# Single expert tiles spread among the whole ones, and routing steps moved between the bodies of the first attention stage

### What does this kernel compute?

```python
# layer 0: linear attention, 16 heads of 8; then top-1 routing over 8 experts, F = 512
Qf, Kf = elu(Q) + 1, elu(K) + 1
Kv, K1 = einsum('bhlm,bhln->bhmn', Kf, Vh), Kf.sum(2)
s = (einsum('bhlm,bhmn->bhln', Qf, Kv) / (einsum('bhlm,bhm->bhl', Qf, K1) + 1e-6)[..., None]) @ Wo
assign = argmax(xn @ centroids.T)
y = disp + relu(layernorm(disp) @ W1[e] + b1[e]) @ W2[e] + b2[e]
# layer 1: a chunked recurrence with decay, group norm and gate; then top-2 of 8 experts
routing = softmax(top_k(xn @ gate_w + gate_b, 2))
y = sum_e routing[:, e] * (gelu(xn @ w1[e] + b1[e]) @ w2[e] + b2[e])
```

### What was edited?

The nine single tiles no longer follow the whole ones: they stand at every fourth place in layer 0 and every eighth in layer 1, from place 7 on, so that the last tile of each layer is a single one. The tables are written through strided views. The loops over tiles are all unrolled, where before the middle of them was a hardware loop of four tiles. The single tiles' tables are made during tiles 1 to 3, not 1 to 4. In layer 0's attention `choose` and `count` of a pair stand together in an odd body, after `divide`, and wait for the logits of that body's own index plus four; its `slots` stand in the next even body, after `divide`; the last pair's `slots` one body earlier; `begins` and `tiles` in bodies 13 and 14 where both were in body 15. SyncE loads the weights of the first four tiles before it waits for the last sends, and all four tiles' rows before the barrier.

```diff
+FIRST_SINGLE, PERIOD = 7, (4, 8)
+RANKED = {3: 0, **{2 * p + 2: p for p in range(1, PAIRS - 1)}}
+def single(la, t):
+    n = t - FIRST_SINGLE
+    return n // PERIOD[la] if n >= 0 and n % PERIOD[la] == 0 else None
 def blocks(la, t):
-    return 1 if isinstance(t, int) and t >= WHOLE[la] else HALVES
+    return HALVES if single(la, t) is None else 1
+def of_singles(table, la):
+    n = PERIOD[la]
+    first = FIRST_SINGLE + 1 - n
+    return table[:, first:first + n * SINGLES].rearrange("p (a b) -> p a b", b=n)[:, :, n - 1]
+def of_whole(table, numbers, la):
+    n = PERIOD[la]
+    first = FIRST_SINGLE + 1 - n
+    pieces = [(table[:, 0:first], numbers[:, 0:first])] if first else []
+    return pieces + [(table[:, first:first + n * SINGLES].rearrange("p (a b) -> p a b", b=n)[:, :, 0:n - 1],
+                      numbers[:, first:first + (n - 1) * SINGLES].rearrange("p (a b) -> p a b", b=n - 1))]
...
-        def tile_rounds(eng, la, first, end, body):
-            start, stop = first, WHOLE[la] - 2
-            while start < WB + 1 or (stop - start) % WB:
-                body(start, start % WB, start // WB)
-                start += 1
-            rounds(eng, start, stop - start, body, WB)
-            for t in range(stop, end):
+        def each_tile(first, end, body):
+            for t in range(first, end):
                 body(t, t % WB, t // WB)
...
-                if g >= LEAD - 1 and g % 2 == 1:
-                    last = ranks((g - LEAD + 1) // 2, bank)
+                if g in RANKED:
+                    last = ranks(RANKED[g], bank)
...
-                if g == G - 3:
+                if g == G - 4:
                     totals()
...
                 if p < PAIRS - 1:
-                    v.wait_ge(s.lg_kept, 2 * p + LEAD)
+                    v.wait_ge(s.lg_kept, 2 * p + 3 if p else LEAD)
...
-                if g % 2 == 0:
-                    if g < G - 2:
-                        slots(g // 2)
-                else:
-                    if g < G - 3:
-                        count((g + 1) // 2)
-                    if g == G - 3:
-                        slots(PAIRS - 1)
-                if g == G - 1:
+                if g == 0:
+                    slots(0)
+                    choose(1)
+                    count(1)
+                if g == G - 4:
+                    slots(PAIRS - 1)
+                divide(g)
+                if g % 2 == 0 and g // 2 + 1 < PAIRS - 1:
+                    slots(g // 2 + 1)
+                if g % 2 == 1 and g // 2 + 2 < PAIRS:
+                    choose(g // 2 + 2)
+                    count(g // 2 + 2)
+                if g == G - 3:
                     begins()
-                divide(g)
-                if g == G - 1:
+                if g == G - 2:
                     tiles()
-                if g % 2 == 0 and g // 2 + 1 < PAIRS:
-                    choose(g // 2 + 1)
-                    if g == G - 4:
-                        count(PAIRS - 1)
...
-                if isinstance(t, int) and 1 <= t <= WB:
-                    (ends, rows_of, past, singles)[t - 1]()
+                if t == 1:
+                    ends()
+                    rows_of()
+                if t == 2:
+                    past()
+                if t == 3:
+                    singles()
...
             arrive(sp)
+            for t in range(WB):
+                first_weights(sp, 0, t)
             for s in (D0.sent0, D0.sent1):
                 sp.wait_ge(s, 16 * GT * G // 2)
-            load_rows(sp, 0, 0, 0)
-            first_weights(sp, 0, 0)
-            load_rows(sp, 0, 1, 1)
+            for t in range(WB):
+                load_rows(sp, 0, t, t)
             sp.wait_ge(phase_done, ENGINES)
-            first_weights(sp, 0, 1)
-            for t in range(2, WB):
-                load_rows(sp, 0, t, t)
-                first_weights(sp, 0, t)
```

More of the change, by code:

```diff
@@ L308, in program @@
         H_EXPERT = th(2 * E + 1)
+        H_TE = th(SINGLES)
         H_PAST = th(SINGLES, 2 * E + 1)
@@ L413, in load_rows @@
             n = blocks(la, t)
-            at = sp.value_load(TR[0:1, bass.ds(t, 1)], min_val=0, max_val=disp[la].shape[0] // P - n)
+            at = sp.value_load(TR[0:1, t:t + 1], min_val=0, max_val=disp[la].shape[0] // P - n)
             sp.dma_start(F_D[q][:, 0:n, :], disp[la].rearrange("(t p) d -> p t d", p=P)
@@ L421, in load @@
             def load(t, q, use):
-                if isinstance(t, int) and t == WHOLE[la]:
+                if t == FIRST_SINGLE:
                     hold(sp, singles_made, la + 1)
-                e = sp.value_load(TE[0:1, bass.ds(t, 1)], min_val=0, max_val=E - 1)
+                e = sp.value_load(TE[0:1, t:t + 1], min_val=0, max_val=E - 1)
                 if la == 0:
@@ L435, in load @@
                 load_result(sp, la, e, q)
-            tile_rounds(sp, la, WB, TILES[la], load)
+            each_tile(WB, TILES[la], load)
         def pool_store_y(pool, la):
@@ L447, in store @@
                         in_=F_Y[q % 2][:, h, :], in_offset=None).then_inc((f.y_out0, f.y_out1)[q % 2], 16)
-            tile_rounds(pool, la, 0, TILES[la], store)
+            each_tile(0, TILES[la], store)
         def all_stored(sp, la):
@@ L704, in result @@
                 pe.wait_ge(f.y_kept if la else E0.summed, t + 1)
-                if la and isinstance(t, int) and t == 1:
+                if la and t == 1:
                     pe.wait_ge(RW.s_kept, CREDIT + G)
@@ L729, in pe_experts @@
                 result(0, 0, 0)
-            tile_rounds(pe, la, 1 + la, n - 1, body)
+            each_tile(1 + la, n - 1, body)
             hidden(n - 1, (n - 1) % WB, (n - 1) // WB)
@@ L907, in keep_logits @@
                                             PS[:, bank, 0:GT * E].rearrange("p (t e) -> p t e", e=E), ACT.Copy)
-                if g >= LEAD - 1 and g % 2 == 1:
-                    p = (g - LEAD + 1) // 2
+                if g in RANKED:
+                    p = RANKED[g]
                     last = nc.scalar.activation(D_EQ[:, p * PT:(p + 1) * PT, :],
@@ L1019, in act_experts @@
                 last_keep()
-                tile_rounds(act, la, 2, TILES[la], lambda t, q, use: hidden(t, q))
+                each_tile(2, TILES[la], lambda t, q, use: hidden(t, q))
                 return
@@ L1025, in act_experts @@
             hidden(0, 0)
-            tile_rounds(act, la, 1, n - 2, both)
+            each_tile(1, n - 2, both)
             for t in (n - 2, n - 1):
@@ L1283, in tiles @@
                 step(v.tensor_scalar(tef, tef, float(E - 1), None, ALU.min))
-                v.tensor_copy(TE[:, 0:n], tef)
+                for table, numbers in of_whole(TE, tef, 0):
+                    v.tensor_copy(table, numbers)
                 step(v.tensor_tensor(D_TT, D_TT, CNT[:, 3, :].unsqueeze(1).to_broadcast([P, n, E]), ALU.mult))
@@ L1288, in tiles @@
                 step(v.scalar_tensor_tensor(out=tef, in0=ITILE[:, 0:n], scalar=2.0, in1=tef, op0=ALU.mult, op1=ALU.add))
-                v.tensor_copy(TR[:, 0:n], tef).then_inc(counts_made, 1)
+                for table, numbers in of_whole(TR, tef, 0):
+                    last = v.tensor_copy(table, numbers)
+                last.then_inc(counts_made, 1)
             return stats, variances, scales, choose, count, slots, begins, tiles
@@ L1423, in tiles @@
             def tiles():
-                n, tef = WHOLE[1], TEF[:, 0:WHOLE[1]]
+                n = WHOLE[1]
+                (te, number), = of_whole(TE, R_TR, 1)
+                (tr, row_of), = of_whole(TR, R_TR, 1)
+                (tef, number), = of_whole(TEF, R_TR, 1)
                 v.tensor_tensor(CNT[:, 4, :], CNT[:, 0, :], CNT[:, 1, :], ALU.subtract)
@@ L1429, in tiles @@
                                      CNT[:, 2, :].unsqueeze(1).to_broadcast([P, n, E]), ALU.is_ge))
-                step(v.tensor_reduce(tef, R_TT, AX.X, ALU.add))
-                step(v.tensor_scalar(tef, tef, float(E - 1), None, ALU.min))
-                v.tensor_copy(TE[:, 0:n], tef)
+                step(v.tensor_reduce(R_TR, R_TT, AX.X, ALU.add))
+                step(v.tensor_scalar(tef, number, float(E - 1), None, ALU.min))
+                v.tensor_copy(te, tef)
                 step(v.tensor_tensor(R_TT, R_TT, CNT[:, 4, :].unsqueeze(1).to_broadcast([P, n, E]), ALU.mult))
@@ L1435, in tiles @@
                 step(v.scalar_tensor_tensor(out=R_TR, in0=ITILE[:, 0:n], scalar=2.0, in1=R_TR, op0=ALU.mult, op1=ALU.add))
-                v.tensor_copy(TR[:, 0:n], R_TR).then_inc(tiles_made, 1)
+                v.tensor_copy(tr, row_of).then_inc(tiles_made, 1)
             names = "choose chosen weights running_totals begins slots tiles"
@@ L1584, in past @@
                 table(v.tensor_tensor(H_PART, H_PAST, wide(H_EXPERT), ALU.mult))
-                v.tensor_reduce(TEF[:, WHOLE[la]:TILES[la]], H_PART, AX.X, ALU.add)
+                v.tensor_reduce(H_TE, H_PART, AX.X, ALU.add)
                 table(v.tensor_tensor(H_PAST, H_PAST, wide(H_STEP), ALU.mult))
```

(28 more changed lines are left out.)

### What does the profiler show before the change?

One profiled execution on the slowest core, in us unless ns is written; L12 is line 12 of the kernel. 1 busy time (PEld: TensorE's weight loads), 2 busy tenths in 40 slices (PEclk: granted clock), 3 DMA queues, 4 the chain that ended last, 5 costly groups with the idle time before them and its releaser, 6 DMA issues.

```text
span 995.1 us, 20613 instructions
## 1 busy us (share of the span) xinstructions
PE 850.0 (85%) x5482; PEld 770.1 (77%) x5482; DVE 677.8 (68%) x1859; ACT 486.8 (49%) x1117; POOL 513.1 (52%) x503
## 2 busy tenths in 40 slices
PE   5998995999995497879999999998999999999700
PEld 4778884899984496768888888887899999999700
DVE  7677784655553978898999999995444444444456
ACT  6477642767764572124444444434344443434356
POOL 2336462455552001477888888771455454545435
PEclk9899997999998556889999999998999999999965
DMA  6931015677775201011111111044677777777678
GB/s 176 387 129 42 25 57 147 190 202 215 211 205 165 109 1 42 22 46 43 50 44 54 43 56 45 30 125 126 193 209 208 212 206 207 210 210 195 193 229 285
DMA packets 152225, 137.97 MB, mean 139 GB/s; under 512 B 14254, under 2 KB 124812, under 8 KB 150892
## 3 DMA queue, kind: packets, MB, share of 16 engines
q1 hardware_dynamic: 139436, 111.05, 38.7%
q0 software_dynamic: 12736, 26.31, 7.7%
HBM read 90.92 MB, written 42.19 MB: 134 GB/s over the span
## 4 chain that ended last, share of the span: by engine, by line
PE 52%; DVE 19%; issue 10%; DMA 7%; ACT 6%; POOL 3%; SPq 2%; DVEq 1%; POOLq 1%; ACTq 0%; PEldq 0%
PE PS L697 15%; PE PS L709 15%; PE PS L759 5%; PE PS L780 4%; DVE ARENA L1765 3%; DMA ybuf<-ARENA,DST 3%; DMA ARENA<-ybuf 2%; PE PS L598 2%; POOL disp L499 2%; DVE XN L1806 2%; PE PS L781 2%; ACT XN_ROWS L864 2%; PE PS L687 2%; DVE B L1781 2%; PE PS L537 1%
## 5 line engine op out<-in xcount | busy, mean ns | idle before, releaser
L445 POOL DMA_INDIRECT ybuf<-ARENA,DST x206 | 197.8, 960 | 238.8 <-DVE ARENA L1681 126.7
L1001 ACT ACTIVATE ARENA<-PS,ARENA 128x256 f32<-128x256 f32 (+1 forms) x448 | 167.6, 456 | 167.5 <-PE PS L697 135.0
L697 PE MATMUL PS<-ARENA,XN 128*128 128x256 f32 (+1 forms) x896 | 204.3, 372 | 12.8 <-issue 7.4
L709 PEld LDWEIGHTS PS<-XN,ARENA 128*128 128x128 f32 x1648 | 200.8, 193 | 5.7 <-ACT ARENA L1001 1.1
L709 PE MATMUL PS<-XN,ARENA 128*128 128x128 f32 x1648 | 203.2, 276 | 0.7 <-ACT ARENA L1001 0.7
L697 PEld LDWEIGHTS PS<-ARENA,XN 128*128 128x128 f32 x896 | 156.2, 194 | 34.6 <-issue 13.4
L780 PE MATMUL PS<-XN,TOEP 128*128 128x256 f32 x512 | 153.6, 382 | 1.5 <-POOL XN L2027 1.5
L2036 POOL DMA_INDIRECT disp<-XN_ROWS,POS x128 | 128.5, 1004 | 38.4 <-issue 38.4
L2027 POOL TENSOR_TENSOR XN<-ARENA 128x1024 f32<-128x1024 f32 x48 | 92.2, 1949 | 94.7 <-ACT ARENA L1075 94.1
L781 PEld LDWEIGHTS PS<-XN,TOEP 128*128 128x128 f32 x512 | 97.6, 191 | 13.0
L499 POOL DMA_INDIRECT disp<-XN_ROWS,POS x64 | 63.6, 993 | 82.3 <-DVE POS L1264 60.7
(11 more groups left out here) (277 smaller groups left out, 1382.6 us busy)
## 6 DMA issues: line engine op xcount, KB each, us to landing
XN<-in_L_ffn_w SPq DMA_DIRECT2D x144, 256.0 KB
XN<-in_L_ffn_W SPq DMA_DIRECT2D x80, 256.0 KB
ARENA<-disp SPq DMA_DIRECT2D x94, 130.0 KB, 2.3
disp<-XN SPq DMA_DIRECT2D x10, 1040.0 KB, 15.9
ARENA<-ybuf SPq DMA_DIRECT2D x32, 256.0 KB, 4.5
X<-in_L_attn_x SPq DMA_DIRECT2D x16, 256.0 KB, 4.5
ARENA<-ybuf SPq DMA_DIRECT2D x8, 512.0 KB, 5.3
ARENA<-XN_ROWS SPq DMA_DIRECT2D x16, 256.0 KB, 2.6
```

The costliest lines, as they stand in the source:

```text
L445: pool.indirect_dma_start(out=ybuf, out_offset=bass.IndirectOffsetOnAxis(ap=DST[:, q, h:h + 1], axis=0), in_=F_Y[q % 2][:, h, :], in_offse ...
L697: last = pe.matmul(PS[:, 2 + 2 * par + c // 2, (c % 2) * SLOT:(c % 2) * SLOT + n], F_W1[q][:, c * P:(c + 1) * P], F_X[par][:, 0:n], start= ...
L709: last = pe.matmul(PS[:, 6 + par, h * D:(h + 1) * D], F_H[par][:, c, h * P:(h + 1) * P], F_W2[q][:, c, :], start=(c == 0), stop=(c == FC - 1))
L1001: last = nc.scalar.activation(F_H[par][:, c, 0:n], PS[:, 2 + 2 * par + c // 2, (c % 2) * SLOT:(c % 2) * SLOT + n], func, bias=F_PAR[par][: ...
```

### How fast was the old version?

| | us |
|---|---|
| median of three runs (lowest, highest) | 993.28 (989.78, 993.78) |
| the profiled execution, its span | 997.4, 995.1 |
| TensorE busy, matmuls | 850.0 (85%) |
| VectorE busy | 677.8 (68%) |
| ScalarE busy | 486.8 (49%) |
| GpSimd busy | 513.1 (52%) |
| TensorE busy in 100 to 125 us (attention, layer 0) | 24.68 of 25 |
| TensorE busy in 150 to 175 us (attention to experts) | 14.22 of 25 |
| TensorE busy in 225 to 275 us (whole tiles, layer 0) | 50.00 of 50 |
| TensorE busy in 300 to 325 us (end of the experts, layer 0) | 11.55 of 25 |
| TensorE busy in 925 to 950 us (end of the experts, layer 1) | 16.50 of 25 |

### What did the forecast say?

TensorE was taken to set the expert stages' pace while tiles are whole, SyncE's load issues in the final singles. Expert stages 8 us plus handover 7.5 less routing 2 gave 13.5 us saved: 980 us, between 971 and 989.

### What happened to the run time?

New time over old: 1.0309, so slower.

The changed kernel takes 1021.69 us (median of four runs, 1018.83 to 1030.39) where the kernel before takes 993.11 us in the same comparison: ratio 1.0309, 95% interval 1.024 to 1.0379. It is slower. The profiled execution took 1018.83 us with a span of 1017.0 us.

What follows compares the result with a forecast made beforehand.

Steps and rivals of the forecast that it cites:

- Expert stages: Both layers' expert stages: spread singles let the load queue keep ahead, 4 us back per layer of 5.6 lost, 8 us.
- Routing order: Layer 0's attention: choice and counts wait for same-body logits, the mask comes late; charged 2 us net of tables removed.
- Handover: Layer 0's attention to experts: GpSimd's sends and drain leave the path, 6 us; first product up to 1.8; some 7.5.
- Unrolling taken as free: The unrolled loops over expert tiles were taken to cost nothing.
- way to the other side: Odd bodies hold TensorE 2 us per pair, spread singles each leave a 0.7 us bubble: 1000 us; slower 0.05.

### Why was the prediction wrong?

The forecast was 980 us, faster by 13.5 us; the kernel became 28.6 us slower (1021.69 us against 993.11). Two causes are of like size.

The first is the spreading of the single tiles. The destination numbers of the expert tiles, which say where in DRAM a tile's rows go, have four buffers, each free only after the tile's indirect stores have landed, and a short tile leaves too little work to cover that. With the singles alone put back to the end the kernel took 1010.32 us, and the two expert stages 417.1 us instead of 425.6.

The second is the new routing order in layer 0's attention, which makes VectorE late with the mask that TensorE waits for. With the old order alone put back the kernel took 1014.58 us and attention 140.5 us instead of 155.2; but the gap from attention to the experts grew from 5.1 to 13.3 us, so that only part of the 14.7 us shows in the total. By the total the spreading costs more, by the stages the order does; the intervals of the two totals overlap (ratios 1.0098 to 1.02 and 1.0158 to 1.0243 to the kernel before), so no rank is shown. A third, smaller cost is the order of SyncE's loads at the handover.

Eight buffers for the destination numbers, with nothing else altered, took the changed kernel to 996.46 us, level with the kernel before in its comparison (996.35 us). That is more than the spreading cost. The two expert stages became 24.1 us shorter, and 11.0 us of that come with the singles at the end as well, so that this wait costs there too. What eight buffers do to the kernel before, with its own routing order and loops, no run measured.

**Expert stages: wrong sign.** The step was that nine singles at the end lose 5.6 us a layer because SyncE needs 2.83 us for a tile's loads, and that spreading them gives 4 us back in each layer. What was not looked at is the resource that a short tile uses up fastest: the number of tiles in flight. From a tile's last product to the free buffer it is 6.3 us in the changed kernel's timeline; two whole tiles last 7.5 us, a whole and a single one 5.6 us. The stages grew from 146.3 and 269.6 us to 150.2 and 275.4 us. With eight buffers they are 141.2 and 260.3 us spread, 142.8 and 263.3 us with the singles last: 4.6 us less, from one execution of each, where 8 had been forecast. Kernels with the singles last and four buffers differ among each other by up to 4.3 us, so that spreading gains anything with eight buffers is likely and not shown.

The 5.6 us were also read too simply. The result that came in at 945.5 us in layer 1 was that of the last tile but one; TensorE ended the last tile at 947.0 us, 24.1 us after the last whole result. And the longest idle piece of TensorE in that stretch of the kernel before was this same wait, not a load (start us, us, what, idle time before it):

```profile
927.63 0.16 DVE L1617 TENSOR_TENSOR ARENA<-ARENA,TEF 128x1 f32<-128x1 f32 x1 [2.82 <-DMA ybuf<-ARENA,DST]
...
928.13 0.29 DVE L1651 COPY ARENA<-PS 128x128 f32<-128x128 f32 x1
...
928.52 1.13 PE L697 MATMUL PS<-ARENA,XN 128*128 128x128 f32 x8 [3.11 <-issue]
```

VectorE could begin a single's destination numbers only when a store had landed, handed the input over behind that (L1651), and TensorE stood for 3.11 us. At the end of layer 0 one such piece was 1.94 us. The wait is a part of what the nine tiles lose: with eight buffers and the singles last they took 22.6 us in layer 1 instead of 24.1. How much of the rest is SyncE's 2.83 us for each tile's loads stays open; no run changed the loads.

The whole chain of the kernel before pointed there too: the landing of `ybuf<-ARENA,DST` has 3.3% of the span, more than any other DMA. Among whole tiles TensorE was busy for all 50 us from 225 to 275 us: there the wait was hidden, but by less than 1 us (7.5 us less the 6.3 us, the copy and the scaling), and a shorter tile used that up.

**Routing order: direction right, size wrong by a factor of seven.** The step charged 2 us for choice and counts standing in one odd body and waiting for their own body's logits. With the old order put back alone attention took 140.5 us instead of 155.2: 14.7 us. TensorE's waits of the kernel after, 20 to 175 us:

```profile
PE PS L631 <- DVE ARENA L1480: 10.5, 5, 3.6
...
PE PS L579 <- DVE XN L1256: 3.3, 1, 3.3
```

and those of the kernel before in 20 to 160 us:

```profile
PE PS L567 <- DVE XN L1244: 3.4, 7, 0.8
...
PE PS L619 <- DVE ARENA L1462: 0.7, 1, 0.7
```

TensorE waited 10.5 us for VectorE's mask where it had waited 0.7 us. Where in the bodies, VectorE's timeline of the kernel after shows (L1241 begins the choice, L1480 is the mask):

```profile
50.15 0.22 DVE L1241 TENSOR_REDUCE MX<-XN 128x8 f32<-128x64 f32 x1 [1.22 <-ACT XN L918]
...
56.33 0.45 DVE L1480 TENSOR_TENSOR ARENA<-PS,BLOCK 128x288 f32<-128x288 f32 x1
...
88.88 0.22 DVE L1241 TENSOR_REDUCE MX<-XN 128x8 f32<-128x64 f32 x1 [1.35 <-ACT WT L925]
...
94.40 0.45 DVE L1480 TENSOR_TENSOR ARENA<-PS,BLOCK 128x288 f32<-128x288 f32 x1
```

Behind choice, counts and moments the mask comes with no wait in brackets: VectorE itself is late, and TensorE has stood for 3.6 and 3.1 us. From one mask to the next the first body took 12.7 us (7.3 in the kernel before), with TensorE's sum of ranks waiting 3.3 us for the counts (L1256); the second took 11.2 (8.2), and later ones up to 10.7. The clock adds to it: in 35 to 56 us TensorE's granted clock was 0.84 of full speed, 1.00 in the kernel before, and the projection behind the wait of 3.3 us took 3.73 us, the next 1.97. With ScalarE copying the logits before its normalizing operations, two odd bodies became 1.2 us shorter each, and the total was 1023.96 us against 1021.69. The late logits were not shown to be more than a small part; how the 15 us divide among counts in the first body, crowding and the tables ahead of the last mask (2.3 us of idle TensorE at 165.5 us) was not measured one by one.

**Handover: mechanism half right.** The step was that sends and drain of GpSimd leave the path, since the positions of the last but one pair come earlier, worth 6 us, and that the first product escapes the half clock, 1.8 us. The drain did leave the path, and the gap from the last attention product to the first expert one went from 10.0 to 5.1 us. But the sends did not end near 148 us: the slower bodies delayed the positions, the sends of the last pair but one began at 137.6 us, as before (138.0), and those of the last pair at 150.2 us. They were off the path because attention ended later still, at 173.3 us. A second thing made the gap short: the tables were complete at 165.1 us, 8.2 us ahead of the last attention product. With the old order and the old places of the singles they were complete at 155.3 us, 1.0 us ahead of it, and the gap was 12.3 us, longer than before: eight weight issues of SyncE, some 6.8 us of the queue, stand between the tables and the first rows. The first product took 3.75 us as before, where later ones take 1.89, so the 1.8 us were not gained either.

**Unrolling taken as free: not shown.** With only the unrolled loops, earlier single tables and early weights left, the kernel took 1004.1 us against 997.11; the gap was 2.3 us longer and each expert stage about 2 us. With the singles last and the new order the stages were within 1 us of the kernel before. That unrolling costs a few us is possible; no run changed it alone.

The forecast had this outcome as its way to the other side, with a chance of 0.05 for slower: 2 us in each pair of bodies and 0.7 us behind each spread tile, 1000 us in all. The sizes were near: 14.7 us over eight pairs are 1.8 each, 8.5 us over 18 tiles 0.5. What makes the bubbles, the store that holds a destination buffer, was not in it.

The two main costs roughly add up. With neither of them the ratio to the kernel before is 1.0083, with the spread singles alone 1.0201, with the new routing order alone 1.0149, and with both 1.0309 (1.024 to 1.0379), where the sum would be 1.0267.

### What carries over to other kernels?

A chain that wraps around the pipeline (result, store, landing, free buffer, next input) is hidden only as long as the tiles between last longer than it; before tiles are made shorter or reordered, compare its length with the shortest run of tiles (here 6.3 us with 5.6), and give buffers that cost a few bytes, such as index lists, more depth than the big ones. An engine with idle time on average can still be late in one body: steps moved together need the slack of that body, not of the stage. And loads issued ahead of others on one queue delay those others by their issue time (6.8 us for eight here), even when their own data is wanted later. When a fix gains more than the change had cost, try it without the change as well: 11.0 of the 24.1 us that the eight buffers brought came without spread tiles too.

### What did the runs show of the hardware?

An indirect store took longer to be known as landed than GpSimd took to issue it: in the changed kernel GpSimd was busy for 0.96 us with the store at 239.27 us, and VectorE's wait for it ended at 242.6 us, 2.4 us after the issue was over. The Trainium skill, in "DMA: Bandwidth & Descriptors", section "Anatomy of one DMA — SWDGE (gpsimd) path", puts a DMA's fixed cost at about 2 us and most of it in the receipt of the write. This trace agrees in size, and can't show the receipt.

Waits of TensorE of 1 or 2 us cost more than their length here, through the clock. In the kernel before, from mask to mask, bodies 0 to 12 took 7.1 to 8.2 us but for bodies 3 and 7, which took 12.1 us. Busy time and granted clock (the last but two) of the kernel before in the body ahead of one of them, in it, and in the body after the other:

```profile
49.00:56.00 7.00, 7.00 (x50) 6.32 (x49) 6.62 (x24) 5.77 (x13) 2.27 (x3) 1.00 0.99 396
56.00:68.50 12.50, 10.15 (x60) 8.66 (x59) 6.48 (x19) 8.50 (x20) 5.61 (x6) 0.86 0.16 54
...
103.40:110.00 6.60, 6.60 (x48) 5.92 (x46) 6.26 (x21) 5.05 (x14) 2.10 (x3) 1.00 0.03 10
```

and TensorE's timeline in the slow one:

```profile
59.83 1.16 PE L633 MATMUL PS<-WA,ARENA 128*128 128x128 f32 x8 [1.68 <-ACT ARENA L926]
...
62.45 0.43 PE L567 MATMUL PS<-XN,UPPER 128*128 128x64 f32 x2 [0.67 <-DVE XN L1244]
...
62.94 3.57 PE L598 MATMUL PS<-WA,ARENA 128*128 128x256 f32 x8
```

After waits of 1.68 and 0.67 us the projection took 3.57 us, where it took 1.89 us at 87.42 us; the mean clock of the stretch was 0.86 of the 2.4 GHz, so part of it ran at 1.2 GHz. In the changed kernel the same happened behind the wait of 3.3 us: 3.73 us for the projection at 39.21 us, 1.97 us at 48.52 us. The change made more such waits, and where they fall differs from run to run: four kernels with the same new attention order (the change itself, and those with singles last, with eight buffers, and with both) took 155.2, 154.8, 149.4 and 150.5 us for the stage. The two short ones are those with eight buffers, which the attention stage does not use; whether that is chance was not tested. A difference of 5 us in one profiled attention stage of this kernel is therefore weak evidence by itself. Of the 24.7 us between the profiled spans of the changed kernel and of the same kernel with eight buffers, the two expert stages account for 24.1; the 5.8 us less of attention are offset by 2.6 us more in the gap and small differences behind.
